# An attention output copied out of its PSUM bank in one piece, with its quarters moved across partitions by DMA

### What does this kernel compute?

```python
# per attention; x is [1, 1024, 256], 32 query heads, 8 key/value heads, head width 64
q, k = rope(x @ Wq), rope(x @ Wk)
v = x @ Wv
attn = einsum('bkgqd,bkld->bkgql', q, k) * SCALE
attn = where(causal, attn, -inf)
p = softmax(attn, axis=-1)
out = einsum('bkgql,bkld->bkgqd', p, v)        # the value product
return out.reshape(B, L, HQ * HD) @ Wo.T
```

### What does the change do?

One ScalarE copy takes the whole bank to a new SBUF tile, o_all. Four DMA transfers within SBUF, issued by SyncE, then write the quarters of o_all to the same two tiles as before (64 partitions x 256 elements each, in pieces of 128 elements, 512 bytes). GpSimd waits for the four transfers where it waited for the copies. The bank is free for the next value product when the one copy is done. SyncE now walks through the same steps as the other engines, and issues the loads of the weights at set steps between the transfers.

```diff
+    per_step[crossed] = 64
...
+        o_all = sb("o_all", [P, PAIRS, 2, P])
         o_parts = [sb(f"o_{part}", [P, PAIRS, P]) for part in ("main", "rest")]
...
                             a.wait_ge(pv_done, at_block(pv_done, last_block(m), it))
                             if real(m - 1, it):
                                 a.wait_ge(pack_done, at(pack_done, m - 1, 1, it))
-                            for part in range(2):
-                                src = o_ps[part * HD:(part + 1) * HD, :].rearrange("p (j x n) -> p j x n", j=PAIRS, x=2)
-                                for x in range(2):
-                                    ins = a.activation(o_parts[part][x * HD:(x + 1) * HD, :, :], src[:, :, x, :], ACT.Copy)
-                            ins.then_inc(o_evac, 1)
+                            a.activation(o_all[:, :, :, :].rearrange("p j x n -> p (j x n)"), o_ps, ACT.Copy).then_inc(o_evac, 1)
...
             @block.sync
             def _(sp):
 
-                with sp.Fori(0, HKV - 1, 1) as it:
-                    for part in range(2):
-                        sp.wait_ge(w.lo_done[part], count(w.lo_done[part], 1, (it, 1)))
-                        w.load(sp, part, bass.ds(it * P + P, P))
+                def step(n, it):
+                    if real(n - 2, it):
+                        m = n - 2
+                        sp.wait_ge(o_evac, at(o_evac, m, 1, it))
+                        for part in range(2):
+                            for x in range(2):
+                                sp.dma_start(o_parts[part][x * HD:(x + 1) * HD, :, :],
+                                             o_all[part * HD:(part + 1) * HD, :, x, :]).then_inc(crossed, 16)
+                    for part, ahead in ((0, 11), (1, 7)):
+                        grp = (n + ahead) // 8
+                        if (n + ahead) % 8 == 0 and 1 <= grp < HKV:
+                            sp.wait_ge(w.lo_done[part], w.at(w.lo_done[part], grp - 1, 1, it))
+                            w.load(sp, part, slice(grp * P, (grp + 1) * P) if it is None
+                                   else bass.ds(it * (2 * P) + grp * P, P))
+                spans(sp, step)
...
                         g.wait_ge(rec_done, at(rec_done, m, 1, it))
-                        g.wait_ge(o_evac, at(o_evac, m, 1, it))
+                        g.wait_ge(crossed, at(crossed, m, 64, it))
                         g.tensor_tensor(packed[:, :, :], o_parts[0][:, :, :], o_parts[1][:, :, :], ALU.add).then_inc(pack_done, 1)
```

More of the change, by code:

```diff
@@ L255, in attention @@
     names = ["at_proj", "at_ev", "at_rab", "at_vhi", "at_rope", "at_tq", "at_qhi", "at_qlo", "at_s", "at_max",
-             "at_exp", "at_t", "at_hi", "at_lo", "at_pv", "at_oev", "at_pk", "at_rec", "at_rows", "at_rc", "at_norm",
+             "at_exp", "at_t", "at_hi", "at_lo", "at_pv", "at_oev", "at_cross", "at_pk", "at_rec", "at_rows", "at_rc", "at_norm",
              "at_ohi", "at_olo", "at_op", "at_add"]
     (proj_done, raw_done, turned_parts, v_hi_done, rope_done, tq_done, qhi_done, qlo_done, s_done, max_done,
-     exp_done, t_done, hi_done, lo_done, pv_done, o_evac, pack_done, rec_done, rows_done, rc_done, norm_done, ohi_done,
+     exp_done, t_done, hi_done, lo_done, pv_done, o_evac, crossed, pack_done, rec_done, rows_done, rc_done, norm_done, ohi_done,
      olo_done, op_done, add_done) = (c.sem(x) for x in names)
```

### What does the profiler show before the change?

One profiled execution on the slowest core, in us unless ns is written; L12 is line 12 of the kernel. 1 busy time (PEld: TensorE's weight loads), 2 busy tenths in 40 slices (PEclk: granted clock), 3 DMA queues, 4 the chain that ended last, 5 costly groups with the idle time before them and its releaser, 6 DMA issues. The chain is left out here.

```text
span 3181.9 us, 53350 instructions
## 1 busy us (share of the span) xinstructions
PE 2769.3 (87%) x16338; PEld 2249.7 (71%) x16338; DVE 2099.8 (66%) x3886; ACT 1986.3 (62%) x4661; POOL 1373.9 (43%) x2173
## 2 busy tenths in 40 slices
PE   5799879899899879987989989986998989987998
PEld 3466557777777768876777777765777777776887
DVE  5444457777777756665777777765777777775666
ACT  3222158788788733336888878865887888873333
POOL 1456355555555212215555555525555555531221
PEclk9566679999999979997999999997999999997999
DMA  1000000000000011100000000000000000001110
GB/s 48 1 1 0 16 14 9 10 10 9 10 4 1 1 50 50 49 25 17 6 10 10 9 10 4 1 1 29 9 10 10 9 10 5 1 1 50 50 45 28
DMA packets 16234, 50.54 MB, mean 16 GB/s; under 512 B 2016, under 2 KB 4960, under 8 KB 15968
## 3 DMA queue, kind: packets, MB, share of 16 engines
q1 hardware_dynamic: 15968, 47.30, 4.5%
HBM read 46.25 MB, written 1.05 MB: 15 GB/s over the span
## 5 line engine op out<-in xcount | busy, mean ns | idle before, releaser
L561 DVE TENSOR_TENSOR pT_lo<-banks,pT_hi 128x512 fp32r<-128x512 f32 x864 | 575.0, 689 | 377.8 <-ACT pT_hi L503 370.0
L503 ACT ACTIVATE pT_hi<-banks 128x512 fp32r<-128x512 f32 x864 | 493.3, 598 | 268.5 <-PE banks L421 261.2
L525 DVE TENSOR_REDUCE nmax<-banks 128x1 f32<-128x768 f32 (+7 forms) x768 | 576.4, 751 | 124.5 <-PE banks L355 120.3
L421 PE MATMUL banks<-ident,prob 128*128 128x128 f32 x3456 | 517.6, 280 | 110.3 <-DVE pT_lo L561 92.5
L507 ACT ACTIVATE prob<-banks,nmax 128x768 f32<-128x768 f32 (+7 forms) x768 | 570.0, 742 | 68.6 <-DVE nmax L525 68.5
L353 PE MATMUL banks<-kT,qT 128*128 128x512 f32 (+3 forms) x2304 | 572.9, 357 | 45.6 <-ACT prob L507 37.5
L353 PEld LDWEIGHTS banks<-kT,qT 128*128 128x128 f32 x2304 | 412.7, 191 | 145.1 <-ACT prob L507 59.0
L421 PEld LDWEIGHTS banks<-ident,prob 128*128 128x128 f32 x3456 | 381.5, 141 | 183.3 <-DVE pT_lo L561 148.2
L433 PE MATMUL banks<-pT_hi,v 128*128 128x512 f32 x864 | 381.8, 442 | 0.0
L623 POOL TENSOR_TENSOR o_packed<-o_main,o_rest 128x256 f32<-128x256 f32 x192 | 141.2, 735 | 541.2 <-ACT o_rest L489 541.2
L436 PE MATMUL banks<-pT_lo,v 128*128 128x512 f32 x864 | 345.5, 400 | 5.1 <-DVE pT_lo L561 5.0
(11 more groups left out here) (194 smaller groups left out, 6079.7 us busy)
## 6 DMA issues: line engine op xcount, KB each, us to landing
w_raw<-in_experts SPq DMA_DIRECT2D x32, 768.0 KB, 4.2
wqkv_raw<-in_ffn_wqkv SPq DMA_DIRECT2D x16, 384.0 KB, 3.0
wo_raw<-in_ffn_wo SPq DMA_DIRECT2D x16, 256.0 KB, 2.7
wqkv_raw<-in_attn_wqkv SPq DMA_DIRECT2D x8, 384.0 KB, 3.0
wo_raw<-in_attn_wo SPq DMA_DIRECT2D x8, 256.0 KB, 2.6
mb_w_in<-in_w_in SPq DMA_DIRECT2D x1, 1344.0 KB, 7.8
x_res<-in_x SPq DMA_DIRECT2D x1, 1024.0 KB, 5.5
rope<-in_ffn_rope SPq DMA_DIRECT2D x2, 512.0 KB, 4.5
```

The source lines that it names most:

```text
L421: ins = pe.transpose(pt[b % 2][:, h * P:(h + 1) * P], prob[m % 2][:, h, j * P:(j + 1) * P], c.ident[:, :])
L503: a.activation(pT_hi[:, b % RING, :], pt[b % 2], ACT.Copy).then_inc(hi_done, 1)
L525: v.tensor_reduce(nmax[:, h:h + 1], s_of(h)[:, 0:(tile(n) + 1) * P], AX.X, ALU.max, negate=True).then_inc(max_done, 1)
L561: v.tensor_tensor(pT_lo[:, b % RING, :], pt[b % 2], pT_hi[:, b % RING, :].bitcast(F32), ALU.subtract).then_inc(lo_done, 1)
```

### How long did it take before?

| | |
|---|---|
| time before, median of 3 | 3176.92 us (3163.03 to 3185.47) |
| the profiled execution's own time | 3183.65 us |
| its span in the profile | 3181.9 us |
| granted TensorE clock over the span | 0.929 of full speed |
| TensorE busy, 440 to 1130 us (the first attention and the norms beside it) | 609.81 of 690 us |
| ScalarE busy, same stretch | 544.24 us |
| VectorE busy, same stretch | 491.79 us |
| GpSimd busy, same stretch | 341.25 us |
| the four copies of L489 | 192 steps, 366 to 383 ns each |
| end of rec_rows (L624) to its turning on TensorE (L410), nine neighbouring steps | 2.2 to 3.6 us |

### What happened to the run time?

The kernel now needs 2.5% more time.

| | before | after |
|---|---|---|
| median time | 3176.48 us | 3254.94 us |
| lowest and highest of 4 runs | 3163.03 to 3185.47 | 3244.16 to 3269.07 |
| the profiled execution's own time | 3183.65 us | 3244.16 us |
| its span | 3181.9 us | 3242.4 us |
| first copy of a value product starts | 441.6 us | 420.8 us |

The ratio is 1.0253 (95% interval 1.0190 to 1.0317): the change made the kernel slower by about 80 us (60 to 101). The stretch ahead of the first attention, which the change does not touch, comes out about 20 us longer in some executions than in others (in the six profiles of this document the first copy starts at 421 to 424 us twice and at 442 to 446 us four times), so single profiles are better compared from the first copy on. There the change is 81.3 us longer (2821.6 less 2740.3).

The account below looks back on a forecast made before the run. TensorE was taken as the attentions' busiest engine (610 of 690 us in the first), idling mostly because banks for turned probabilities come free late. Sum: 3177 - 58 (copy) + 19 (stalls) = 3138 us, range 3075 to 3240.

Parts of the forecast that it names:

- ScalarE saves 0.93 us a step and 0.3 us of it, 58 us in all, reach the end: Attentions, ScalarE: four copies (1.53 us) become one (0.60 us); most covered by TensorE's work, 58 us over 192 steps gained.
- A transfer of 64 KB lands in 2.1 us: Transfers behind the copy: about 2.1 us to landing, from a line through 2.7 us for 256 KB and 4.2 for 768.
- An issue holds the queue 0.33 us, so the four land 3.3 us after the copy: SyncE's queue: fourth transfer issued 1.1 us after the first; GpSimd's sum starts about 2.3 us later than before.
- Most of the delay is hidden by the slack between the spreading and its turning; the rest is 0.1 us a step, 19 us: rec_rows to its turning on TensorE: slack 2.2 to 3.6 us; tight steps stall a few tenths, 19 us charged.
- Weight loads cost nothing: SyncE's loads of the weights: they stay far ahead of their use and cost nothing.
- The strongest way to the other side: Transfers take 4.5 us or more, TensorE waits over 1 us for rec_rows: about 3270 us; slower by over 1% 0.27.

### Why was the prediction wrong?

The kernel became 80 us slower (3254.94 us, ratio 1.0253), where 3138 us and faster by over 1% was forecast. Main cause: the sum of the two parts on GpSimd, which now waits for four transfers, has the spreading of the reciprocals (rec_rows) behind it in GpSimd's order, though that spreading needs none of the transferred data; TensorE takes its turning in order and stood still for it 98.4 us in the profile, 6.1 before. With the spreading put ahead of the sum and everything else kept, the kernel took 3165.25 us, ratio 0.9946: 98 of the 80 + 58 = 138 us that the transfers cost came back (the 58 us are what the one copy gains where there are no transfers). By single profiles, from the first copy to the end, it is 92 of 129 us. Moving the spreading can hardly have gained anything else: in the kernel before and in the one without transfers TensorE's wait for it is 6.1 and 3.2 us in all. So with its order mended the change gains 15 us over the kernel before, where as written it loses 80.

Point by point:

- **ScalarE saves 0.93 us a step and 0.3 us of it, 58 us in all, reach the end.** Right in size. The copy takes 0.61 us in place of 1.53, and with the one copy and no transfers, which leaves the quarters out of place, the kernel took 3127.76 us, ratio 0.9818, 58 us less than before (42 to 74; 47 us by the profiles from the first copy on). The 0.3 us were a guess that no row gave, so the closeness is partly luck. The wait that it rested on, of the turnings for the low parts, fell by 14 us; of the 47 us, 24 are time in which no matmul ran and 23 are shorter matmul time.
- **A transfer of 64 KB lands in 2.1 us.** Right: 2.0 us in the median.
- **An issue holds the queue 0.33 us, so the four land 3.3 us after the copy.** This step failed first. The 0.33 us came from a weight load, a transfer of another form. The issues within SBUF took 0.60 us each and followed each other every 0.64 us, so the fourth was issued 1.93 us after the first, not 1.1. With 2.0 us to landing and 0.14 us from there to the sum, a handover that the prediction left out, the sum started 4.07 us after the copy, which is 3.0 us later than before, not 2.3.
- **Most of the delay is hidden by the slack between the spreading and its turning; the rest is 0.1 us a step, 19 us.** This term failed by the step above, and here the 19 us became 138. In the kernel without transfers the copy ends 5.13 us (median of the second attention) ahead of the turning of rec_rows. The sum and the spreading take 1.08 us and a handover 0.05, so a sum that starts up to 4.0 us after the copy does not hold up the median step. The forecast 3.3 us to landing (3.4 to the sum) lie inside that. The measured 4.07 us lie on it, and tighter steps stall: 32 of 57 in the second attention, 108 of 192 in all. A smaller delay confirms it. With the same bytes in two transfers, which leave the quarters out of place, the sum started after 2.91 us and the kernel took 3149.00 us, ratio 0.9899, by the ratios 26 us above the kernel without transfers; with four it is 138 us above. So the last 1.15 us of delay a step, 221 us over 192 steps, cost 112 us (100 by the profiles from the first copy on).
- **Weight loads cost nothing.** Right when alone: with the loads at set steps, the four copies back and no transfers within SBUF the kernel took 3182.21 us, ratio 0.9998.
- **The strongest way to the other side.** It said that transfers one behind another take 4.5 us or more, TensorE waits over 1 us in most steps for rec_rows, which it takes in order, and the time is about 3270 us. This was the mechanism that came, and the time was 3255 us. But it came at 4.07 us, with waits of 0.9 us on average in 108 of 192 steps. The risk was named and its threshold set too high: the slack was known as 2.2 to 3.6 us, and the delay was 3.0.

What is left: with the spreading ahead of the sum the kernel is still 41 us above the one without transfers, 37 us by the profiles from the first copy on. Two waits of TensorE, both behind the late sum, come near to that. The turning of queries and keys waits 35.1 us in place of 12.4, behind a VectorE that waits 46.5 us for the sum, and the output projection at the end of each attention waits 18.9 us in place of 5.6: 36 us together.

The profiles from the first copy to the end split the loss further. The rows are before, the change, the spreading ahead of the sum, and no transfers; the number ahead of the first bracket is the time in which matmuls ran, and the last three columns are granted clock, DMA share and GB/s:
```profile
441.58:3181.90 2740.32, 2427.11 (x14638) 2026.16 (x14638) 1892.06 (x3556) 1875.35 (x4463) 1179.60 (x1977) 0.97 0.05 16
420.84:3242.40 2821.56, 2445.29 (x14638) 2054.07 (x14638) 1881.86 (x3557) 1728.33 (x3887) 1164.81 (x1977) 0.96 0.13 34
423.72:3153.20 2729.48, 2405.23 (x14638) 2033.89 (x14638) 1878.57 (x3557) 1723.65 (x3887) 1194.76 (x2169) 0.97 0.14 35
444.22:3137.10 2692.88, 2403.63 (x14638) 2027.53 (x14638) 1877.01 (x3557) 1720.91 (x3887) 1180.02 (x1977) 0.97 0.05 17
```
The same 14638 matmuls ran in all four. Of the 92 us that the spreading's place gave back, 52 are time without a matmul and 40 are shorter matmul time. So with the stalls the matmuls themselves took longer as well. Part of that can be the clock, granted at 0.96 of full speed with the change and at 0.97 in the others; how much was not separated, and the profile only models where a matmul ends. The traffic is not the cause of it, since the third row has the same transfers.

In 16 of the 192 steps with the change the sum started 5 us or more after the copy. There one of the transfers took 3.0 to 3.9 us to land in place of 2.0. Why is open. A weight load right behind on the same queue does not explain it: 36 steps had one, and 34 of these were not late.

The second attention alone, before and then with the change (1490 to 2120 us):
```profile
1490.00:2120.00 630.00, 569.49 (x3550) 467.66 (x3548) 459.50 (x857) 510.47 (x1281) 320.73 (x591) 1.00 0.02 7
```
```profile
1490.00:2120.00 630.00, 555.39 (x3429) 460.20 (x3426) 438.11 (x829) 450.25 (x1074) 314.42 (x589) 0.98 0.13 31
```
In the same 630 us TensorE did 3429 matmuls in place of 3550, 3.4% fewer, while one took 162.0 ns in place of 160.4 (busy time over count), 1.0% more, at a granted clock of 0.98 in place of 1.00. Set against the kernel before, the loss is mostly more standing and a little slower work.

### What carries over to other kernels?

When an operation on an in-order engine gets a longer wait, list what stands behind it on that engine and who needs it, and move ahead whatever does not depend on the wait: that one move was worth 98 us here, more than the 58 us that the shorter copy gained. Price a chain of transfers on one queue by issues as well as by landing, and take the issue time from a transfer of the same form: 0.33 us from another form stood here for 0.60. Where the estimated delay comes near to the slack, compare it with the whole spread of the slack and not with its middle: 1.15 us of delay a step, from 2.91 to 4.07 us, turned a gain of 1.0% into a loss of 2.5%.

### What did the runs show of the hardware?

- An issue on SyncE's queue of a transfer within SBUF took 0.60 us (medians 601 and 607 ns) with 128 pieces of 512 bytes and about as long (medians 594 and 616 ns) with 256. The issue of a weight load of 256 or 384 KB took 0.33 us in the median before the change and 0.33 to 0.45 us after it. The cost did not follow bytes or pieces; what in the form makes the difference was not tried. The Trainium skill (DMA: Bandwidth & Descriptors, Issuing engines are not separate DMA queues) calls the time to initiate a DMA "usually small relative to the DMA itself"; here one issue was 0.3 of the 2.0 us to landing, and three in front of the fourth took 1.93 us, as long as its landing; the measurement decides.
- Landing took 2.0 us for 64 KB and 2.2 us for 128 KB within SBUF. The Trainium skill (DMA: Bandwidth & Descriptors, Anatomy of one DMA) gives, for transfers that GpSimd issues, about 2.0 us fixed plus the bytes over 436 GB/s. Worked out for these sizes that is an estimate of 2.15 and 2.3 us; these transfers were issued by SyncE, and their times agree with it within 0.15 us.
- One ScalarE copy of 128 x 512 out of the bank took 0.61 us, four of 64 x 256 took 1.53 us.
